# Moving events in the order of one attention and feed-forward kernel: far maxima, mixes, rests of unit 1, and P.V visits

## The diff under test

- The maximum of the two parts of the far maxima (`far_max`, `far_low`) was part of the event `mt`; it becomes an event `join`, placed in step 1 (step 2 in unit 0), ahead of the P.V visit.
- P.V visits of a unit: before in steps 1, 3, 6 and 9 (with the last three steps of the unit before in step 1), now in steps 1, 4 and 9.
- The exponents of the first far tiles go into a buffer of their own, `first_far`, and the first far addition reads it and writes `acc_sb`.
- The first output projection stands behind the visit of step 1, the third in step 6 in place of 5. The row sums of the far half stand in step 4.
- The rests of unit 1 and the rests of the weights of unit 2 are computed by GpSimd in place of VectorE; two fills of a row of ones on GpSimd stand later, and the last tile of the first layer norm goes from GpSimd to VectorE.
- The feed-forward's mixes stand half a step to a step later, and its Exp and Ln are two events.

```diff
@@ def slot(u):
-        at[1, "a"] += out_project(0, prev)
-        at[1, "b"] += visit(prev, 9, 10, 11) + visit(u, 0) + acc(prev, 9, 10, 11) + acc(u, 1)
-        at[3, "b"] += row_sums(1, prev)
+        at[1, "b"] += joined(u) + visit(prev, 9, 10, 11) + visit(u, 0) + acc(prev, 10, 11) + acc(u, 1) + out_project(0, prev)
+        at[4, "b"] += row_sums(1, prev)
         at[2, "b"] += out_project(1, prev)
-        at[5, "a"] += out_project(2, prev)
+        at[6, "a"] += out_project(2, prev)
...
-    at[3, "b"] += visit(u, 1, 2) + acc(u, 2, 3)
-    at[6, "b"] += visit(u, 3, 4, 5) + acc(u, 5, 6)
-    at[9, "b"] += row_sums(0, u) + visit(u, 6, 7, 8) + acc(u, 7, 8)
+    if after < NP:
+        at[3, "b"] += turn(0, after)[1:]
+    at[3, "b"] += acc(u, 2, 3)
+    at[4, "b"] += visit(u, 1, 2, 3)
+    for s in (6, 7, 8):
+        at[s, "b"] += acc(u, s - 1)
+    at[9, "b"] += row_sums(0, u) + visit(u, 4, 5, 6, 7, 8) + acc(u, 8)
+    if u < NP - 1:
+        at[10, "b"] += acc(u, 9)
...
     if u == 0:
-        at[1, "c"] += split(1, 1)[:1]
+        at[0, "c"] += [("wvlo", dict(u=2))]
+        at[1, "c"] += split(0, 1)[1:] + split(1, 1)[:1]
...
+        at[2, "c"] = joined(0) + at[2, "c"]
...
-        counts = (0, 0, 0, 0, 4, 3, 2, 2, 2, 3, 2, 2)
+        counts = (0, 0, 0, 0, 4, 1, 3, 3, 2, 3, 2, 2) if u == 1 else (0, 0, 0, 0, 4, 3, 2, 2, 2, 3, 2, 2)
...
-    for f, first in enumerate((0, 6, 12, 17)):
-        for kind, part, behind, place in (("ffs", 1, 0, "b"), ("ffs", 0, 0, "c"), ("ffx", 1, 1, "a"), ("ffx", 0, 1, "c"), ("ffk", 0, 2, "b"),
-                                          ("ffr", 0, 3, "a"), ("ffe", 0, 4, "a"), ("ffd", 0, 4, "c"), ("ffg", 0, 5, "b"), ("ffv", 0, 6, "a")):
+    for f, first in enumerate((0, 6, 12, 16)):
+        for kind, part, behind, place in (("ffs", 1, 0, "c"), ("ffs", 0, 1, "c"), ("ffx", 1, 2, "c"), ("ffx", 0, 3, "a"), ("ffk", 0, 3, "b"),
+                                          ("ffr", 0, 4, "a"), ("ffe", 0, 5, "b"), ("ffl", 0, 6, "a"), ("ffd", 0, 6, "a"), ("ffg", 0, 6, "c"), ("ffv", 0, 7, "b")):
@@ def beginning():
-    ev += values(2, 0) + values(3, 0) + split(0, 1) + [("wvhi", dict(u=2)), ("wvlo", dict(u=2)), ("warm", dict(k=5))]
+    ev += values(2, 0) + values(3, 0) + split(0, 1)[:1] + [("wvhi", dict(u=2)), ("warm", dict(k=5))]
@@ ScalarE, do_qk
-                    if j == 0:
+                    if j == 0 and half == 0:
                         act.wait_ge(S["g_ready"], e.acc_free)
+                    elif j == 0:
+                        act.wait_ge(S["pv_done"], len(TILES) * (e.u - 1) + e.n + 1)
+                        act.wait_ge(S["acc_done"], added_through(e.u - 1, e.n + 2))
@@ VectorE
-            def do_mt(e):
-                if e.far:
-                    dve.wait_ge(S["max_done"], len(CHUNKS) * (e.u + 1))
-                    tt(far_max[:, :, :], far_max[:, :, :], far_low[:, :, :], ALU.max).then_inc(S["max_joined"], 1)
+            def do_join(e):
+                dve.wait_ge(S["max_done"], len(CHUNKS) * (e.u + 1))
+                tt(far_max[:, :, :], far_max[:, :, :], far_low[:, :, :], ALU.max).then_inc(S["max_joined"], 1)
@@ GpSimd
+            def do_lo(e):
+                if e.u != 1:
+                    return
+                pool.wait_ge(S["hi_ready"], e.before("hi_ready"))
+                cols = slice(HALF * e.half, HALF * e.half + HALF)
+                ins = tt(parts[:, 2 + e.c, cols], turned_in(e)[:, 2 * e.c, :], parts[:, e.c, cols].bitcast(F32), ALU.subtract)
+                if e.c == 1:
+                    ins.then_inc(S["lo_alone"], 1)
...
-                tt(a, a, probs(e.n), ALU.add).then_inc(S["acc_done"], 1)
+                tt(a, first_far[:, h, :] if half and j == 1 else a, probs(e.n), ALU.add).then_inc(S["acc_done"], 1)
```

More of the change, by code:

```diff
@@ L115, in far_row, with joined @@
     return [("mt", dict(far=1, u=u))]
+def joined(u):
+    return [("join", dict(u=u))]
 def values(k, u):
@@ L162, in slot @@
     at[8, "b"] += v_second
-    at[3, "b"] += visit(u, 1, 2) + acc(u, 2, 3)
-    at[6, "b"] += visit(u, 3, 4, 5) + acc(u, 5, 6)
-    at[9, "b"] += row_sums(0, u) + visit(u, 6, 7, 8) + acc(u, 7, 8)
+    if after < NP:
[7 more added lines that the diff above has]
+        at[10, "b"] += acc(u, 9)
     if after < NP:
         at[2, "a" if u else "c"] += project(0, 0, after)
-        at[3, "a"] += project(0, 1, after) + turn(0, after)
-        at[(6, "c") if u else (7, "a")] += split(0, after)[:2]
+        at[3, "a"] += project(0, 1, after) + turn(0, after)[:1]
+        at[6, "c"] += split(0, after)[:2]
         at[7, "b"] += project(1, 0, after)
@@ L233, in beginning @@
     ev += [("stats", dict(q=0)), ("stats", dict(q=1)), ("ln", dict(half=0))]
-    ev += [("stats", dict(q=2)), ("stats", dict(q=3)), ("whi", dict(u=0)), ("wlo", dict(u=0)), ("warm", dict(k=18))]
+    ev += [("stats", dict(q=2)), ("stats", dict(q=3)), ("whi", dict(u=0)), ("wlo", dict(u=0)), ("row_of_ones", {}), ("warm", dict(k=18))]
     ev += [("xt", dict(half=0, c=c)) for c in range(CK)]
@@ L290, in signals @@
         "hi": dict(hi_ready=1, hi_first=int(f.get("u") == 0 and f.get("half") == 0)),
-        "lo": dict(lo_ready=f.get("c", 0)),
+        "lo": {"lo_alone" if f.get("u") == 1 else "lo_ready": f.get("c", 0)},
         "operands": {"operands_second" if f.get("part") else "operands_first": 16 * Q_DMAS},
@@ L308, in signals @@
         "max": dict(max_done=1),
-        "mt": dict(max_joined=f.get("far", 0), mrow_copied=1, row_near=32 * (1 - f.get("far", 0)), row_far=32 * f.get("far", 0)),
+        "join": dict(max_joined=1),
+        "mt": dict(mrow_copied=1, row_near=32 * (1 - f.get("far", 0)), row_far=32 * f.get("far", 0)),
         "stats": dict(ln_stats=f.get("q", 0) % 2),
-        "ln": dict(ln_aggr=1, ln_var=1, ln_log=1, ln_rstd=1, xn_ready=1, xn_last=1),
+        "ln": dict(ln_aggr=1, ln_var=1, ln_log=1, ln_rstd=1, xn_ready=1, xn_last=f.get("half", 0)),
         "xb": dict(xb_ready=1),
         "xsum": dict(xT_ready=1),
+        "row_of_ones": dict(row_of_ones=2),
         "xt": dict(x_hi_ready=1, x_lo_ready=1),
@@ L323, in signals @@
         "ffr": dict(sig_split=2),
-        "ffe": dict(sig_exp=1, sig_ln=1),
+        "ffe": dict(sig_exp=1),
+        "ffl": dict(sig_ln=1),
         "ffd": dict(sig_diff=1),
@@ L373, in numbered @@
             sum_last[e.u, e.half] = e.after("g_ready")
-        if kind == "qk" and TILES[e.n][1] == 0 and e.u > 0:
+        if kind in ("qk", "acc") and e.u > 0 and (e.u - 1, TILES[e.n][0]) in sum_last:
             e.acc_free = sum_last[e.u - 1, TILES[e.n][0]]
@@ L437, in kernel_program @@
         acc_sb = sb("acc_sb", [P, 2, 2, HALF])
+        first_far = sb("first_far", [P, 2, HALF])
         rec = sb("rec", [P, HALF])
@@ L470, in kernel_program @@
                              "consts", "zeroed"))
-        N_SMALL, N_WEIGHTS, N_CONSTS = 3, 2, 5
+        N_SMALL, N_WEIGHTS, N_CONSTS = 3, 2, 3
         block = ctx.enter_context(nc.Block())
@@ L487, in probs @@
             if j == 0:
-                return acc_sb[:, half, h, :]
+                return first_far[:, h, :] if half else acc_sb[:, half, h, :]
             return p_sb[:, P_AT[n]:P_AT[n] + HALF - first_column(n)]
@@ L568, in do_xt @@
                 pe.wait_ge(S["xn_ready"], e.half + 1)
-                pe.wait_ge(S["xn_last"], e.half + 1)
+                if e.half:
+                    pe.wait_ge(S["xn_last"], 1)
                 for k in range(4):
@@ L632, in do_qk @@
                     wait_operands(pe, e.u, half)
+                    pe.wait_ge(S["row_of_ones"], 2)
                     pe.wait_ge(S["row_far" if half else "row_near"], 32 * (e.u + 1))
@@ L843, in do_qk @@
                 if e.u == 0 and half == 1:
-                    act.wait_ge(S["lo_ready"], 4)
+                    act.wait_ge(S["lo_alone"], 2)
                 if e.u == 0 and e.n == BO_TILE:
@@ L885, in do_ffe, with do_ffl @@
                 A(gate, gate, ACT.Exp).then_inc(S["sig_exp"], 1)
+            def do_ffl(e):
                 act.wait_ge(S["sig_exp"], e.f + 1)
@@ L893, in _ @@
             run(act, dict(wvhi=do_wvhi, sum=do_sum, last_sum=do_last_sum, ln=do_ln, xt=do_xt, whi=do_whi, rope=do_rope, hi=do_hi, near_operands=do_near_operands,
-                          far_rounded=do_far_rounded, far_rest=do_far_rest, vproj=do_vproj, spread=do_spread, qk=do_qk, mt=do_mt, ffs=do_ffs, ffk=do_ffk, ffe=do_ffe, ffg=do_ffg))
+                          far_rounded=do_far_rounded, far_rest=do_far_rest, vproj=do_vproj, spread=do_spread, qk=do_qk, mt=do_mt, ffs=do_ffs, ffk=do_ffk, ffe=do_ffe, ffl=do_ffl, ffg=do_ffg))
         @block.vector
@@ L927, in do_ln @@
                 dve.wait_ge(S["ln_rstd"], e.half + 1)
-                for t in tiles[:3]:
+                for t in tiles if e.half == 0 else tiles[:3]:
                     ins = ts(xn[:, t, :], out_acc[:, t, :], mv[:, t, 0:1], rstd[:, t:t + 1], ALU.subtract, ALU.mult)
@@ L937, in do_wlo @@
             def do_wlo(e):
-                if e.u < 2:
+                if e.u < 3:
```

(35 more changed lines are left out.)

## The program it belongs to

```python
xn = _layernorm(x, axis=-1)
x = x + attn(xn, W_in, b_in, W_out, b_out) + ffn(xn, W_r, W_k, W_v, mu_r, mu_k)
# attn
proj = x @ W_in.T + b_in                    # q, k, v
q = _rope(q, sin, cos); k = _rope(k, sin, cos)
att = softmax(where(mask, q k^T / 8, -inf))
y = att @ v;  return y @ W_out.T + b_out
# ffn
xr = mu_r * x + (1 - mu_r) * x_prev;  xk = mu_k * x + (1 - mu_k) * x_prev
r = sigmoid(xr @ W_r.T);  k = relu(xk @ W_k.T) ** 2
return r * (k @ W_v.T)
```

## Where the time went without the edit

| what | before |
|---|---|
| median of 3 runs | 375.3 us (373.99 to 376.14) |
| profiled execution | 374.62 us, span of its slowest core 372.9 us |
| spans of the cores | 366.6 to 372.9 us |
| granted TensorE clock, per core | 0.982 to 0.991 |
| TensorE matmul busy | 343.8 us (92%), 1723 instructions |
| VectorE busy | 247.0 us (66%) |
| ScalarE busy | 166.0 us (45%) |
| GpSimd busy | 266.4 us (71%) |
| busy TensorE in 0 to 60 us | 49.6 us |
| busy TensorE in 60 to 300 us | 230.8 us |
| busy TensorE in 300 to 373 us | 63.4 us |

### Profiler output for the unedited kernel

How to read it: one execution, slowest core, us unless ns; L and a number is a source line. 1 busy time by engine, 2 the same in 40 slices (tenths; PEclk the granted TensorE clock), 3 DMA queues, 4 the chain that set the end, 5 groups by cost and what they waited for, 6 DMA issues and landing times.

```text
span 372.9 us, 6067 instructions; the slowest of 8 cores (366.6 to 372.9 us)
## 1 busy us (share of the span) xinstructions
PE 343.8 (92%) x1723; PEld 234.1 (63%) x1723; DVE 247.0 (66%) x543; ACT 166.0 (45%) x331; POOL 266.4 (71%) x352
## 2 busy tenths in 40 slices
PE   6888799989989999999999999999997999979994
PEld 2556478745656676757675767576854756665652
DVE  3869973388459836984698469846966666834642
ACT  1440622544255426542655264526454653518441
POOL 7646627768867987787779767976798567672770
PEclk9999989989999999999999999999999999989999
DMA  6884387001950294029501950194039400000002
GB/s 145 253 219 125 92 180 190 2 0 31 228 139 0 66 215 92 0 51 218 127 4 29 229 110 0 21 223 99 0 104 224 99 0 2 1 0 2 0 28 85
DMA packets 18672, 33.89 MB, mean 91 GB/s; under 512 B 4048, under 2 KB 11216, under 8 KB 18640
## 3 DMA queue, kind: packets, MB, share of 16 engines
q1 hardware_dynamic: 17632, 32.28, 37.2%
q10 hardware_dynamic: 1008, 1.23, 1.3%
HBM read 7.22 MB, written 1.05 MB: 22 GB/s over the span
## 4 chain that ended last, share of the span: by engine, by line
PE 69%; DVE 8%; DMA 7%; SPq 5%; issue 4%; POOL 3%; ACT 2%; ACTq 1%; DVEq 0%
PE y_ps L652 15%; PE g_ps L618 9%; PE st_ps L638 8%; PE st_ps L639 7%; PE g_ps L587 7%; PE g_ps L684 6%; DMA k<-parts 5%; PE g_ps L599 4%; PE g_ps L659 4%; DMA out_acc<-x 2%; PE g_ps L694 2%; SPq L525 2%; DVE parts L967 2%; PE g_ps L702 2%; PE g_ps L710 2%
## 5 line engine op out<-in xcount | busy, mean ns | idle before, releaser
L1131 POOL TENSOR_TENSOR acc_sb<-acc_sb,p_sb 128x512 f32<-128x512 f32 (+3 forms) x154 | 153.0, 1025 | 28.9 <-PE y_ps L652 28.9
L853 ACT ACTIVATE p_sb<-st_ps 128x512 f32<-128x512 f32 (+3 forms) x160 | 73.7, 468 | 106.6 <-PE st_ps L639 93.5
L638 PE MATMUL st_ps<-q,k 128*128 128x512 f32 (+1 forms) x192 | 75.7, 395 | 1.3 <-ACT p_sb L853 1.0
L618 PE MATMUL g_ps<-k,q 128*128 128x384 f32 (+3 forms) x192 | 63.1, 374 | 7.3 <-DMA k<-parts 3.2
L1008 DVE CUSTOM_DVE_ANT_0 masked<-g_ps,mask_b 128x256 bf16<-128x256 f32 (+3 forms) x128 | 61.0, 499 | 9.7 <-PE g_ps L618 8.9
L639 PE MATMUL st_ps<-q,k 65*128 65x512 f32 (+1 forms) x192 | 67.5, 352 | 0.0
L1012 DVE TENSOR_REDUCE far_low<-g_ps 128x1 f32<-128x384 f32 (+1 forms) x64 | 41.7, 651 | 24.2 <-PE g_ps L618 24.2
L652 PE MATMUL y_ps<-p_sb,v 128*64 128x512 f32 (+3 forms) x320 | 56.6, 472 | 0.0
L618 PEld LDWEIGHTS g_ps<-k,q 128*128 128x128 f32 (+1 forms) x192 | 35.8, 192 | 30.1 <-issue 15.8
L1118 POOL TENSOR_SCALAR_AFFINE_SELECT p_sb<-p_sb 128x128 f32<-128x128 f32 x112 | 35.1, 329 | 21.4 <-ACT p_sb L853 20.9
L994 DVE TENSOR_TENSOR out_acc<-g_ps,out_acc 128x512 f32<-128x512 f32 x32 | 22.0, 686 | 37.2 <-PE g_ps L684 37.2
(11 more groups left out here) (112 smaller groups left out, 514.4 us busy)
## 6 DMA issues: line engine op xcount, KB each, us to landing
k<-parts SPq DMA_DIRECT2D x84, 128.0 KB, 3.9
q<-parts SPq DMA_DIRECT2D x28, 256.0 KB, 4.1
q<-parts SPq DMA_DIRECT2D x32, 128.0 KB, 3.7
w_raw<-wqk SPq DMA_DIRECT2D x7, 256.0 KB, 4.3
out_acc<-x SPq DMA_DIRECT2D x4, 256.0 KB, 5.8
wv_raw<-wv SPq DMA_DIRECT2D x4, 256.0 KB, 5.4
wo_sb<-wo SPq DMA_DIRECT2D x1, 1024.0 KB, 6.4
k<-parts SPq DMA_DIRECT2D x16, 64.0 KB, 2.5
```

Of the source, the lines that this page charges most:

```text
L618: done(e, mm(g[:, 0:width], q_sb[s][0:rows, 0, h, P * t:P * t + P], k1[s][0:rows, h, lo:lo + width], start=True, stop=True))
L638: mm(st, k1[s][:, h, P * j:P * j + P], q_sb[s][:, 0, h, q], start=True, stop=False)
L853: A(probs(e.n), st_ps[e.n % 2][:, c0:HALF], ACT.Exp, scale=SCALE).then_inc(S["exp_done"], 1)
L1131: tt(a, a, probs(e.n), ALU.add).then_inc(S["acc_done"], 1)
```

## A guess before measuring

TensorE was taken to bound the kernel; 5.7 + 2.5 + 2.1 + 1.5 = 11.8 us, with a third off, left 7.8 us of gain. That gave 367.5 us, between 363 and 372.5 us.

## Measured

The edit cost 2.0% of the run time.

| what | time | ratio to the kernel before |
|---|---|---|
| kernel before | 375.5 us (median of 4) | 1 |
| changed kernel | 382.9 us (380.0 to 384.8, 4 runs) | 1.020 (1.013 to 1.027) |
| changed kernel, timed again beside two experiments | 382.8 us (before there: 375.6 us) | 1.0175 (1.013 to 1.022) |

The account below looks back on a forecast made before the run.

Parts of the forecast that it names:

- TensorE bounds the kernel, and only its stream and waits that end on it count: Mid-run, TensorE is busy 39.3 of 40 us and the other engines have slack, so only its stream or waits can give time.
- An fp32 visit costs 0.38 us by itself, and 15 fewer give 5.7 us: fp32 matmul groups between rounded ones: 8 fewer P.V visits and 7 fewer by appending first output projections, 0.38 us each, 5.7 us.
- 2.5 us of the 4.9 us for the joined maxima come back: Two waits, in unit 0 and the last slots; the join issued ahead of the projection preceding the transpose returns about 2.5 us.
- 2.1 us in the opening: Opening's score-bank wait, from VectorE computing unit 1's rests ahead of the maxima; mostly gone with GpSimd computing them, counted 2.1 us.
- less a third: Discount on the summed 11.8 us, for next waits behind removed ones in the opening and later mixes; leaves 7.8 us.
- 1.5 us of the waits in front of output projections: TensorE's waits in front of output projections, 3.5 us in all, of which 1.5 us was counted as gain.
- The list of waits: TensorE's waits before the change: 4.9 us for joined maxima, 2.1 us in the opening, 3.5 us in front of output projections.
- The way to the other side: In-order GpSimd's slow subtractions delay masks and additions: half a microsecond eight times, 6 us in the opening, about 377.5 us; slower 0.05.
- The 6 us that I put into the opening: Opening's share of the loss if GpSimd's slow subtractions hold up masks and additions in unit 0: 6 us.

## Review

### Why the prediction was wrong

I predicted 367.5 us and faster; the kernel takes 382.9 us, 7 us more than before.

**The main cause.** Two things that the change does on the side cost more than it gains. First, it moves the far row sums and a P.V visit from step 3 to step 4, which takes 2.1 us from the TensorE work that covers the way of the far maxima's row (copy, two DMA issues, landing: 5.5 to 6.2 us). TensorE then waits 0.9 to 1.6 us before the first far tile in each of units 1 to 5 of the slowest core, and 5.1 to 6.3 us in all on each of the eight. With the far transpose alone put earlier, the waits of units 2 to 5 were gone on every core and the kernel took 378.4 in place of 382.8 us; with the row sums and the visit alone put back into step 3 (its third tile left to the visit of step 9), all the waits were gone and it took 374.7 us; with the transpose alone put later in the kernel before, the waits appeared and it took 386.8 us. Second, it lets GpSimd do two additions ahead of masks that the visit of step 1 needs, and beside a subtraction of VectorE. With those additions alone put back it took 377.9 us, with the row waits still there. With the transpose early and the additions back, and all else of the change kept, it took 371.4 us.

Where in the run the time went (us, mean of the eight cores of one profiled execution, two for the changed kernel):

| kernel | start to far transpose of unit 1 | from there to that of unit 5 | from there to the end |
|---|---|---|---|
| before | 93.1 | 150.5 | 123.1 |
| changed | 92.1, 91.0 | 159.2, 159.6 | 121.8, 121.7 |
| changed, far transpose early | 91.7 | 152.7 | 126.8 |
| changed, additions back | 91.3 | 157.4 | 122.5 |
| changed, both | 90.8 | 150.2 | 122.6 |

The whole loss, some 9 us, lies in the middle units, and the two causes together account for all of it there: 6.5 and 1.8 us come back singly, 9.0 with both. The opening and the end did get 2 to 3.5 us shorter. With both causes mended the middle takes as long as before, so the fewer visits gained next to nothing in it; most of what that kernel gains stands in the opening.

Point by point:

- *TensorE bounds the kernel, and only its stream and waits that end on it count.* Right. In the stretch from 180 to 220 us its idle time rose from 0.7 to 1.9 us, and the time followed, while VectorE, ScalarE and GpSimd were less busy than before.
- *An fp32 visit costs 0.38 us by itself, and 15 fewer give 5.7 us.* Wrong, the mis-sized term. I read the cost from an output projection and took it for the switch to and from fp32. It belongs to the projection: its four matmuls and the 256 columns behind them take 0.68 + 0.31 us where the change left it between other matmuls, and 0.78 + 0.30 us where the change put it behind a P.V visit, so not less. Added up from start to start in unit 3, the first three projections took 2.14 us before and 2.12 after, the P.V matmuls 8.24 before and 8.09 after; the rounded matmul behind the visit of step 6, which the change removed, cost 0.1 us more than elsewhere (384 columns in 0.28 against 0.18 us). One visit fewer is worth about 0.25 us, 8 of them 2 us, and the seven appended projections nothing.
- *2.5 us of the 4.9 us for the joined maxima come back.* The direction was right and the size too small: both waits are gone, all 4.9 us, since the join ahead of the visit has the whole visit as cover. They stood in units 6 and 7 (2.65 and 2.25 us), and not one of them in unit 0 as I had read.
- *2.1 us in the opening.* About right. The wait itself is gone. The far transpose of unit 0 comes at 51.9 us in the changed kernel and at 50.7 us in its second profiled execution (mean of the eight cores), against 53.1 us before: 1.3 to 2.4 us earlier, where 2.1 us less a third is 1.4. The slowest core alone shows less (53.75 against 54.37 us), as it waited 3.1 us for the first operands and had a clock of 0.66 from 30 to 40 us; four other cores had no wait over 0.4 us for them and a clock of 1.00.
- *1.5 us of the waits in front of output projections.* All 3.5 us are gone; up to 1.4 + 1.2 us for banks in front of score chunks came in their place.
- *The list of waits was taken as complete, and new waits were put at nothing outside GpSimd's masks.* This is the step that turned the sign. I asked which waits the change removes and not which distances it shortens. The kernel before shows no wait for the far row because it had 6.66 us of cover for about 5.7 us of way (as the changed kernel shows it), 1 us to spare, and the change takes 2.1. No row of the waits could show this; the timeline between the transpose and the first far tile could.
- *The way to the other side.* I gave slower 0.05 and named GpSimd holding up masks, with 377.5 us. The masks were part of it: the visit of step 1 grew from 2.3 to 3.0 us in some units. The 6 us that I put into the opening did not happen, it got shorter, and the row was not in this theory.

The Trainium skill's page "SBUF — State Buffer", section "Who interferes with whom", states that a VectorE instruction with two SBUF inputs contends with a GpSimd instruction that reads SBUF. The trace agrees: VectorE's subtraction of two SBUF tiles took 1.20 us beside additions and 0.70 us without. A reduction from PSUM took 0.68 us in both kernels, as that section has it for instructions with at most one SBUF input.

What stays open: in the middle units the additions cost 1.8 us by the table above. By the times of the kernels they cost 5 us, by span times clock 3.5 us; the rest is not seen in the profiled executions and was not traced. Together the two edits gave more than singly (11.4 against 4.4 + 5.0 us), which is within the intervals. What makes the row's way 4.7 us at one time and 6.2 us at another was not tested, nor whether the operand traffic beside it is the reason.

### What to carry to other kernels

Before an event moves across another, look for what is produced ahead of it and consumed behind it, and measure that distance against the way of the data: a list of waits shows only covers that are already too short, not those that have 1 us left. Size the gain of merging visits from a visit of the same kind, at both of its edges, not from a neighbour with other shapes. On an engine that works in order, what stands ahead of the item that TensorE waits for matters more than how busy the engine is.

### What the runs showed of the hardware

- A row of 4 KB, sent as two DMAs of 2 KB beside the operand traffic, was usable 3.4 us after its second issue had ended (unit 3 of the changed kernel), about as long as a 128 KB operand copy needed from its issue (median 3.7 us).
- A wait of TensorE can be followed by a stretch at the lower clock. In the kernel with the far transpose early, TensorE waited 3.4 us for a mix of the feed-forward, and from 330 to 340 us the granted clock was 0.66, that is for part of it at 1.2 in place of 2.4 GHz. In the changed kernel three cores that waited 2.2 to 3.1 us near 30 us had 0.66 or 0.67 from 30 to 40 us, and four whose waits there were at most 1.4 us had 1.00. It was not so each time: in the kernel before, a wait of 2.65 us at 285 us had a clock of 1.00 behind it. These are the wait of 3.4 us and what came behind it, the eight matmuls taking 3.2 us where eight of the same shape took 1.54 us just before:

```profile
333.22 3.75 PE L710 MATMUL g_ps<-wv_raw,cos_sb 128*128 128x256 f32 x8 [3.37 <-DVE wv_raw L1050]
336.42 0.99 PE L654 MATMUL st_ps<-q,k 128*128 128x512 f32 x1
```

So a wait can cost more than its length; in this run the slowest core (377.1 us) was also the one with the lowest mean clock (0.973).
